# An attention kernel: each head's tokens sorted by hash bucket, so that most score blocks need no coefficient multiply

**Profiler page.** The page is one execution under the profiler, slowest core; times in us unless marked ns, Lnnn a source line. Parts: engine busy times, 40 slices in busy tenths (PEclk is TensorE's granted clock), DMA queues, the critical chain, the costliest instruction groups (busy, mean ns, idle before and its releaser), DMA issues.

```text
span 5710.5 us, 134787 instructions
## 1 busy us (share of the span) xinstructions
PE 5193.0 (91%) x46928; PEld 2226.8 (39%) x46928; DVE 4935.6 (86%) x5634; ACT 4614.1 (81%) x4259; POOL 2117.8 (37%) x3905
## 2 busy tenths in 40 slices
PE   6757999999999999999999999999999999999898
PEld 3432333333333333333333333333333333333366
DVE  6658989998989999899989898998989898989833
ACT  1117989898989989898989898998989898999811
POOL 2213433333434444443433343443444343444211
PEclk7768999999999999999999999999999999999978
DMA  2234444444443444444444444344444444443200
GB/s 67 75 92 112 122 115 120 118 121 118 120 116 106 119 116 123 115 120 118 120 118 120 116 120 116 106 119 114 120 116 122 115 120 118 120 119 100 75 26 33
DMA packets 278575, 620.79 MB, mean 109 GB/s; under 512 B 159395, under 2 KB 198396, under 8 KB 267516
## 3 DMA queue, kind: packets, MB, share of 16 engines
q0 software_dynamic: 81920, 469.83, 27.1%
q1 hardware_dynamic: 195900, 141.36, 11.6%
HBM read 569.13 MB, written 41.94 MB: 107 GB/s over the span
## 4 chain that ended last, share of the span: by engine, by line
PE 76%; issue 11%; DVE 10%; POOL 2%; ACT 0%; DMA 0%; DVEq 0%; POOLq 0%; SPq 0%
PE psum L789 33%; PE psum L759 15%; PE psum L768 14%; DVE work L1107 5%; PE psum L792 4%; PE psum L776 3%; PE psum L777 3%; DVE coeff_sb L1055 1%; PE psum L849 1%; PE psum L843 1%; DVE k_op L1040 1%; PE psum L831 1%; DVE work L880 1%; PE psum L852 1%; POOL work L507 0%
## 5 line engine op out<-in xcount | busy, mean ns | idle before, releaser
L1107 DVE TENSOR_TENSOR work<-psum,coeff 128x1024 f32<-128x1024 f32 (+1 forms) x4096 | 4283.6, 1086 | 401.4 <-PE psum L768 239.1
L649 ACT ACTIVATE work<-work 128x1792 f32<-128x1792 f32 x2048 | 3476.2, 1697 | 304.4 <-DVE work L1107 205.2
L789 PE MATMUL psum<-work,v_op 128*32 128x512 f32 x16384 | 2216.3, 609 | 54.4 <-issue 23.0
L759 PE MATMUL psum<-q_op,k_op 128*128 128x512 f16 x4096 | 1230.2, 382 | 299.6 <-DVE work L1107 229.7
L565 POOL TENSOR_TENSOR pace<-pace 1x1 f32<-1x1 f32 x2048 | 423.8, 207 | 2752.4 <-ACT work L647 2418.2
L647 ACT ACTIVATE work<-psum 128x512 f32<-128x512 f32 x2048 | 1190.3, 581 | 103.5 <-PE psum L777 99.9
L543 POOL DMA_INDIRECT coeff<-coeff_rows,row_of x1024 | 1034.3, 1010 | 271.7 <-POOL pace L565 114.1
L792 PEld LDWEIGHTS psum<-work,v_op 128*32 128x32 f32 x16384 | 550.3, 111 | 1228.2 <-issue 1227.7
L768 PE MATMUL psum<-q_op,k_op 128*128 128x512 f16 (+1 forms) x4096 | 1028.1, 333 | 0.0
L789 PEld LDWEIGHTS psum<-work,v_op 128*32 128x32 f32 x16384 | 331.4, 108 | 999.5 <-issue 940.3
L792 PE MATMUL psum<-work,v_op 128*32 128x64 f32 x16384 | 622.4, 220 | 0.0
(11 more groups left out here) (121 smaller groups left out, 1928.2 us busy)
## 6 DMA issues: line engine op xcount, KB each, us to landing
codes<-code_rows SPq DMA_DIRECT2D x32, 1024.0 KB
k_op<-q_parts SPq DMA_DIRECT2D x128, 128.0 KB
q_op<-q_parts SPq DMA_DIRECT2D x128, 128.0 KB
nu_b<-nu_rows SPq DMA_DIRECT2D x32, 512.0 KB
coeff<-coeff_rows,row_of POOLq DMA_INDIRECT x1024
v_rows<-work SPq DMA_DIRECT2D x16, 512.0 KB, 3.0
q_parts<-work SPq DMA_DIRECT2D x32, 256.0 KB, 3.2
q_near_parts<-work SPq DMA_DIRECT2D x32, 256.0 KB, 3.4
```

The source lines that it names most:

```text
L649: act.activation(work[:, n % P_SLOTS, 0:MULT], work[:, n % P_SLOTS, 0:MULT], ACT.Exp, scale=SCORE).then_inc(probs_ready, 1)
L759: mm = pe.matmul(x_pair[:, j * BANK:(j + 1) * BANK], k_op[odd][:, t * P:(t + 1) * P], q_op[odd][:, q0:q0 + BANK], start=True, stop=True)
L789: pe.matmul(acc[half][32 * j:32 * (j + 1), :], v_op[odd][:, t, :], probs[:, j, :, :], start=(t == 0), stop=False, tile_position=(0, 32 * j))
L1107: dve.tensor_tensor(work[:, n % P_SLOTS, q0:q0 + width], tile, coeff[:, t % C_SLOTS, half * MULT + q0:half * MULT + q0 + width], ALU.mult) ...
```

**Starting point.**

- median of 3 runs: 5732.82 us (5713.94 to 5735.61)
- profiled execution: 5712.65 us, span 5710.5 us
- busy: PE / DVE / ACT / POOL: 5193.0 (91%) / 4935.6 (86%) / 4614.1 (81%) / 2117.8 us (37%)
- mean granted TensorE clock: 0.956
- DMA: 278,575 packets, 620.79 MB
- chain that ended last: PE 76%, issue 11%, DVE 10%, POOL 2%

**Task.**

```python
q = (x @ Wq.T + bq).reshape(B, S, H, Dh)          # keys are the queries
v = (x @ Wv.T + bv).reshape(B, S, H, Dh)
qa = jnp.concatenate([q, jnp.ones((B, S, H, 1), q.dtype)], axis=-1)
bits = (jnp.einsum('bshe,en->bshn', qa, hyperplanes) >= 0).astype(jnp.int32)
buckets = jnp.einsum('bshn,n->bsh', bits, 2 ** jnp.arange(NH, dtype=jnp.int32))
scores = jnp.einsum('bhsd,bhtd->bhst', q, q) / jnp.sqrt(jnp.float32(E))
same = (b_hs[:, :, :, None] == b_hs[:, :, None, :]).astype(scores.dtype)
attn = jax.nn.softmax(scores * (NB - 2 + same), axis=-1)
out = jnp.einsum('bhst,bhtd->bhsd', attn, v)
```

**Modification.** Within a head, tokens are now taken in the order of their buckets. The first stage stores one payload row of 256 bytes for each token and head (query in high and low fp16 parts, value, bucket code, shift). For each pair of heads VectorE counts tokens by bucket (equality rows, running sums) and TensorE turns this into each token's rank. GpSimd scatters the payload rows to their ranks in HBM, one indirect DMA for each 128 tokens, two heads' worth a pair; SyncE loads them back, as values and by a transposing DMA as operand rows. Results are stored in sorted order and gathered back by rank, again 32 indirect DMAs a head. The row-by-row coefficient fetch is gone.

A head is now 8 chunks of 512 queries, each of 8 steps; a step is four key tiles against the chunk, 2048 columns as two units of 1024, in three PSUM slots of two banks. Key tiles of other chunks can share a bucket with the chunk's queries only at its two edge buckets; extra contraction rows, masked to these buckets, add the nearer coefficient, so ScalarE takes the exponential straight from PSUM. Only the chunk's own four key tiles (one in every second step) are still multiplied by a coefficient on VectorE, 512 columns in place. VectorE makes the masked key and query rows for the next chunk during the current one. Nothing is computed twice in the scores, and the short second value matmuls are gone; each column group of the value matmuls now takes a key tile of its own, and four small matmuls fold the groups at the end of a chunk. On TensorE the two units of scores of step n + 2 come in a row, then the values of step n.

```diff
+PAY = 128
+V_AT, E_AT = 32, 64
+SHIFT, MINUS_NU, CODE, NU = 112, 113, 114, 115
+LEFT, RIGHT, OWN = 0, 1, 2
+
+X_SLOTS, P_SLOTS = 3, 4
+SLOT_OF = [u % X_SLOTS for u in range(UNITS - 1)] + [1]
+LAST_USE = [max(w for w in range(-UNITS, u) if SLOT_OF[w % UNITS] == SLOT_OF[u]) for u in range(UNITS)]
+SCATTERS = 4
+HALF_RANK = 2048.0
...
+def key_tiles(c, step):
+
+    others = [t for t in range(TT) if t // DIAG != c]
+    own = [t for t in range(TT) if t // DIAG == c]
+    at = step // 2 * 7 + step % 2 * 4
+    if step % 2:
+        return [others[at], own[step // 2], others[at + 1], others[at + 2]]
+    return others[at:at + 4]
+
+
+def side(c, t):
+    return OWN if t // DIAG == c else LEFT if t // DIAG < c else RIGHT
...
+    pay_rows = nc.dram_tensor("pay_rows", (HEADS, TOKENS, PAY + 8), UINT16).ap()[:, :, 0:PAY]
+    pay_sorted = nc.dram_tensor("pay_sorted", (SEQ, PAY), UINT16).ap()
+    att_sorted = nc.dram_tensor("att_sorted", (SEQ, DH), FP32).ap()
...
-                sp.dma_start(v_rows[bass.ds(g * GROUP, GROUP), :].rearrange("(k p) c -> p k c", p=P), v_sb).then_inc(v_stored, 16)
-                for part in range(2):
-                    sp.dma_start(q_parts[part, :, bass.ds(g * GROUP, GROUP)].rearrange("(f p) s -> p f s", p=P), q16[part]).then_inc(q_stored, 16)
-                    sp.dma_start(q_near_parts[part, :, bass.ds(g * GROUP, GROUP)].rearrange("(f p) s -> p f s", p=P), q16_near[part]).then_inc(q_stored, 16)
+                sp.wait_ge(pay_ready, g * 2 + 2)
+                for k in range(SUB):
+                    sp.dma_start(pay_rows[:, bass.ds(g * GROUP + k * P, P), :].rearrange("h p c -> p h c"), staged[:, k, :, :].bitcast(UINT16)).then_inc(pay_stored, 16)
...
+            def load_payload(q):
+                sp.dma_start(payload[:, :, :].bitcast(UINT16), pay_at(*head_of(q)).rearrange("(i p) c -> p i c", p=P)).then_inc(pay_in, 16)
...
+            def turn_payload(odd, done):
+
+                for i in range(SCATTERS):
+                    sp.wait_ge(scattered[i], done * (16 * TT // SCATTERS))
+                rows = pay_sorted.rearrange("(i p) c -> p i c", p=P)
+                sp.dma_start(v_op[:, odd, :, 0:DH].bitcast(UINT16), rows[:, :, V_AT:V_AT + 2 * DH]).then_inc(head_in[odd], 16)
+                sp.dma_start(key_code16[:, odd, :].bitcast(UINT16), rows[:, :, CODE], allow_slow_non_contiguous=True).then_inc(head_in[odd], 16)
+                sp.dma_start_transpose(turned_pay[:, odd, :].bitcast(UINT16), pay_sorted).then_inc(t_in[odd], 16)
+
+            def widen_codes(odd, nth, done):
+
+                sp.wait_ge(t_in[odd], nth * 16 + 16)
+                sp.dma_start(side_rows[odd], turned_pay[CODE:NU + 1, odd, :]).then_inc(side_kept, 16)
+                sp.wait_ge(side_kept, done * 16)
+                sp.dma_start(codes[:, odd, :], side_rows[odd][0:1, :].broadcast_to((P, SEQ))).then_inc(head_in[odd], 16)
+
+            def load_queries(odd, c, also=None):
+
+                par, cols = c % 2, slice(c * BANK, (c + 1) * BANK)
+                hi_lo = turned_pay[0:2 * DH, odd, cols]
+                for i in range(2):
+                    if i and also:
+                        also()
+                    sp.dma_start(queries[2 * DH * i:2 * DH * (i + 1), par, :, :], hi_lo.unsqueeze(1).broadcast_to((2 * DH, 3, BANK))).then_inc(base_in[par], 16)
...
+            sp.wait_ge(set_up, 1)
+            turn_payload(0, 1)
+            widen_codes(0, 0, 1)
+            load_payload(1)
+            key_base(0, turned_pay[:, 0, :], key_base_in[0])
+            load_queries(0, 0)
+            with sp.Fori(0, PAIRS) as pair:
+                for g in range(PAIR_CHUNKS):
+                    odd, c = g // CHUNKS, g % CHUNKS
+                    h = pair * 2 + odd
+                    sp.wait_ge(exp_done, pair * UNITS + (g * CHUNK_UNITS + 4))
+                    if c < CHUNKS - 1:
+                        load_queries(odd, c + 1, (lambda: sp.wait_ge(rank_psum, pair + 1)) if g == 1 else None)
+                    else:
+                        load_queries(1 - odd, 0)
+                        key_base(0, turned_pay[:, 1 - odd, :], key_base_in[0])
...
+                    if c == 3:
+                        turn_payload(1 - odd, h + 2)
+                    if c == 4:
+                        widen_codes(1 - odd, pair + odd, h + 2)
+                    if c == 5:
+                        load_payload((h + 2) & (ALL_HEADS - 1))
...
+            def scatter(odd):
+                for t in range(TT):
+                    pool.indirect_dma_start(pay_sorted, bass.IndirectOffsetOnAxis(rank_put[:, odd, t:t + 1], 0),
+                                            payload[:, t, :].bitcast(UINT16), None).then_inc(scattered[t % SCATTERS], 16)
+
+            def gather(done, h, odd):
+
+                pool.wait_ge(att_kept, done * 16 + 16)
+                pool.wait_ge(att_added, done)
+                settle(1)
+                for t in range(TT):
+                    pool.indirect_dma_start(att_tok[:, t, :], None, att_sorted,
+                                            bass.IndirectOffsetOnAxis(rank_get[:, odd, t:t + 1], 0)).then_inc(gathered[t % SCATTERS], 16)
+                for i in range(SCATTERS):
+                    pool.wait_ge(gathered[i], done * (16 * TT // SCATTERS))
...
-            def fetch_coefficients(odd, t):
-
-                pool.indirect_dma_start(coeff[:, t % C_SLOTS, :], None, coeff_rows[odd],
-                                        bass.IndirectOffsetOnAxis(row_of[odd][:, t:t + 1], 0)).then_inc(coeff_in[t % C_SLOTS], 16)
-
...
-                    act.wait_ge(masked_ready, pair * STEPS + (n + 1))
-                    act.activation(work[:, n % P_SLOTS, MULT:], x_masked[n % 2], ACT.Exp, scale=FAR * SCORE).then_inc(masked_exp, 1)
-                    act.wait_ge(scaled, pair * (2 * STEPS) + (2 * n + 4))
-                    act.activation(work[:, n % P_SLOTS, 0:MULT], work[:, n % P_SLOTS, 0:MULT], ACT.Exp, scale=SCORE).then_inc(probs_ready, 1)
+                    for half in range(2):
+                        u = 2 * n + half
+                        if n % 2 and half == 0:
+                            act.wait_ge(diag_done, pair * (STEPS // 2) + (n // 2 + 1))
+                        else:
+                            act.wait_ge(filled, pair * UNITS + (u + 1))
+                        act.activation(work[:, n % P_SLOTS, half * UNIT:(half + 1) * UNIT], x_slot[SLOT_OF[u]], ACT.Exp,
+                                       scale=FAR * SCORE).then_inc(exp_done, 1)
...
+            def fill(pair, u):
+
+                n = u // 2
+                odd, c, step = n // HEAD_STEPS, n % HEAD_STEPS // CHUNK_STEPS, n % CHUNK_STEPS
+                if step == 0 and u % 2 == 0:
+                    pe.wait_ge(prep_ready, pair * PAIR_CHUNKS + (n // CHUNK_STEPS + 1))
+                pe.wait_ge(exp_done, pair * UNITS + (LAST_USE[u] + 5))
                 for j in range(2):
-                    q0 = half * HALF + j * BANK
-                    mm = pe.matmul(x_pair[:, j * BANK:(j + 1) * BANK], k_op[odd][:, t * P:(t + 1) * P], q_op[odd][:, q0:q0 + BANK], start=True, stop=True)
-                mm.then_inc(pair_ready, 1)
-
...
+                    t = key_tiles(c, step)[u % 2 * 2 + j]
+                    mm = pe.matmul(x_slot[SLOT_OF[u]][:, j * BANK:(j + 1) * BANK], keys[:, c % 2, t * P:(t + 1) * P],
+                                   queries[:, c % 2, side(c, t), :], start=True, stop=True)
+                mm.then_inc(filled, 1)
 
             def values(pair, n):
 
-                odd, t, half = place(n)
-                if t == 0:
-                    pe.wait_ge(acc_free, pair * 4 + (odd * HALVES + half + 1))
-                pe.wait_ge(probs_ready, pair * STEPS + (n + 1))
-                pe.wait_ge(masked_exp, pair * STEPS + (n + 3))
-                probs = work[:, n % P_SLOTS, 0:HALF].rearrange("p (a j r) -> p j a r", j=4, r=32)
-                near = work[:, n % P_SLOTS, HALF:].rearrange("p (a j r) -> p j a r", j=4, r=32)
-                for j in range(4):
-                    pe.matmul(acc[half][32 * j:32 * (j + 1), :], v_op[odd][:, t, :], probs[:, j, :, :],
-                              start=(t == 0), stop=False, tile_position=(0, 32 * j))
-                for j in range(4):
-                    mm = pe.matmul(acc[half][32 * j:32 * (j + 1), BANK - EXPD // 4:], v_op[odd][:, t, :], near[:, j, :, :],
-                                   start=False, stop=(t == TT - 1), tile_position=(0, 32 * j))
+                odd, c, step = n // HEAD_STEPS, n % HEAD_STEPS // CHUNK_STEPS, n % CHUNK_STEPS
+                if step == 0:
+                    pe.wait_ge(acc_free, pair * PAIR_CHUNKS + (n // CHUNK_STEPS + 1))
+                pe.wait_ge(exp_done, pair * UNITS + (2 * n + 6))
+                for j, t in enumerate(key_tiles(c, step)):
+                    mm = pe.matmul(acc[c % 2][32 * j:32 * (j + 1), :], v_op[:, odd, t, :], work[:, n % P_SLOTS, j * BANK:(j + 1) * BANK],
```

(146 more changed lines are left out.)

762 lines of the change are left out of this document (391 added, 371 removed).

**Effect.** Run time went up by 2.7%.

The changed kernel took 5882.64 us (median of 4, 5880.52 to 5891.18) against 5730.69 us: 1.0273 times the time of before, with a 95% interval of 1.025 to 1.0297. It is slower by 2.7%.

What follows compares the result with a forecast made beforehand. ScalarE was taken as nearest to the bound, with 2.10 us a step: loop 4300 + other stages 797 + added sorting 130 + query-load stalls 160 = 5387 us. Predicted 5390 us, 8 in 10 within 5140 to 5740.

Steps and rivals of the forecast that it cites:

- all else: Outside the attention loop: 797 us for the other stages as before, plus 130 us added for sorting and storing.
- ScalarE's work per step: Attention loop: with 256 columns fewer, two activations of 1024 columns at about 1.03 us each, a step 2.06 us.
- TensorE's work per step: Attention loop: four score matmuls at 0.25 us each and values of 1.07 us, at most 2.07 us a step.
- The forecast of 2.10 us a step: Attention loop: ScalarE's 2.06 us with some handshake, 2.10 us a step, so 4300 us for the loop.
- VectorE's long multiplies leave the path; what replaces them is short and mostly early.: Attention loop, VectorE: long multiplies stop setting the step, and their short replacements were given no time of their own.
- The count of tokens: Sorting: a count placed before the loop, with scatters, transposing load and first preparation; no separate time given.
- The added cost around the loop: Count, 32 scatters, transposing load, unhidden first preparation before the loop, and first-stage row stores: 130 us added.
- the short rows cost the first stage time: First stage: 131,072 stored rows of 256 bytes take about 440 us of all engines, 28 us a group.
- Stalls of the query loads: Attention loop: bursts of some 25,000 short packets a head hold up query loads, 5 us a head, 160 us.
- The feared slower case: Attention loop: bursts delay the next chunk's queries 20 us a head, 640 us, giving 5870 us; slower overall had chance 0.12.
- TensorE's clock: TensorE, idle more often, might be granted less: 0.73 with gaps against 0.98 in the loop; called a smaller chance.

**Why the prediction was wrong.**

The kernel was forecast at 5390 us, faster by 6%, and took 5883 us, slower by 2.7%. The main cause is a hand-over inside the attention loop. In every second step one unit of scores has to pass from TensorE by way of VectorE to ScalarE, it is late on both legs, and ScalarE is idle for most of the multiply itself. ScalarE stood 936 us for this in the profiled run. With VectorE's multiply taken out, and one load of each head made plain for all these trials, the kernel took 5496 us in place of 5874.

Term by term: the loop was put at 4300 us and stalls in it at 160, and it took 4888; all else was put at 797 + 130 us and took 990. Of the 588 us that the loop lies above 4300, the hand-over accounts for 355 (4876 us with the multiply, 4521 without), and some 220 lie mainly at the ends of head pairs and behind the count of tokens, where the kernel without the multiply stands too.

- **ScalarE's work per step: right, and even better than said.** The two activations of a step were put at 2.06 us. Four in a row take 3.77 us, so a step needs 1.89 us of ScalarE. But ScalarE was no longer what set the step, which took 2.39 us in the mean.
- **TensorE's work per step: right.** At most 2.07 us was forecast for four score matmuls and the values. Without VectorE's multiply a chunk of 8 steps takes 16.63 us, 2.08 us a step with the folding of the sums. The forecast of 2.10 us a step holds inside the chunks of a kernel in which VectorE hands over nothing; its whole loop takes 2.21 us a step.
- **The step that failed: "VectorE's long multiplies leave the path; what replaces them is short and mostly early."** It put the cost of the new short operations, and of the multiply that stays, on the path at nothing. The replacements were never added up. In 600 us of the loop, some 32 chunks, VectorE has 1079 operations and is busy 473 us: about 34 operations and 15 us a chunk, as much as ScalarE (478 us). Nor are they early: between the first and the second multiply of a chunk stand eight operations and a wait; with the multiply itself that is 5.13 us, where ScalarE needs a new one each 3.77 us. With mask and key rows for one of seven other key blocks only, the kernel took 5641 us, 233 us less. With the copy of the sums moved behind the key rows, and no work taken away, it took 5791 us, 83 us less. The multiply itself is the larger part: by an estimate from the trace, of ScalarE's 936 us some 520 pass while it runs, 246 while the filled unit waits for VectorE, and 137 before TensorE has filled it.
- **TensorE's order was not weighed at all.** With both units of scores in a row and then the values, the slot of the unit to be multiplied stands free for 0.67 us in the median, 1.58 us where the folding comes too, before TensorE begins to fill it. With the values put between the two units the kernel took 5661 us, 213 us less and 1% faster than before the change. Together with few key rows this gives 5497 us, the time without any multiply; so two causes meet in the one hand-over, and neither alone explains it. In both of these kernels TensorE is busy almost without a break inside the chunks, so it sets the pace that is left.
- **The count of tokens: priced only ahead of the loop.** It also runs inside the loop for each next pair, eight running sums of 1.28 us, nearly all ahead of one chunk's four multiplies, where the gaps are up to 3.39 us. Without it the kernel took 5664 us, 210 us less, of which some 24 us may have come before the loop. The removals overlap, so these gains are not to be added.
- **The ends of head pairs: left out.** 2048 steps were taken at one time for all. Without the multiply a chunk takes 16.6 us in most places, but 21.8 us at the start of a pair and 19.4 at its end, and 22.0 and 18.7 us for the fourth, with the count, and the fifth (medians): about 16.5 us a pair, 265 us in all, for which 2.10 us a step left some 45. In the kernel before, the loop was only some 20 us longer than 2048 steps of 2.40 us.
- **The added cost around the loop: too small.** 130 us was forecast, and the traces show 214: 80 in the first stage, 82 between it and the loop, and 52 behind the loop, where the last head's results are stored, fetched back by 32 indirect DMAs and added. This tail was forgotten. That the short rows cost the first stage time was seen rightly: stored with 4 KB in a row in place of 256 bytes the kernel took 5810 us, 64 us less. The Trainium skill, page "DMA: Bandwidth & Descriptors", section "Specifications", names 512 B as the least transfer for full rate; the traces agree in direction, with a DMA share of 0.73 for the short pieces and 0.26 for the same bytes in long ones, and no run here tried sizes between 256 bytes and 4 KB.
- **Stalls of the query loads, 160 us: did not happen.** From 2000 to 2600 us no wait of VectorE or TensorE for a query or key load is in the list of waits, although the core moved over a million packets in the whole execution. The feared slower case, in which these loads hold up the loop, was wrong too: the kernel became slower by another mechanism, and that its 5870 us lie near the measured time is chance. Replacing the transposing load by a plain one moved the time by 9 us, within the spread.
- **TensorE's clock: next to no part in it.** The granted clock was 0.99 over the loop, before and after. It dips where a pair of heads ends, to 0.91 in 2145 to 2165 us; what part this has in the longer chunks there was not tried.

What stays open: the pieces of the 82 us between the first stage and the loop were read from the trace (a count of 12.6 us, 32 scatters of about 1.25 us each, the transposing load and a first preparation that nothing hides) and not tried one by one. Why the first chunk of a pair takes 5 us longer is open. Not tried either: how fast the kernel would be with all rows kept and both orders mended; no count together with another change; and more lead for the multiply, by another division of PSUM or another place of the own key tile, though the multiply's own 0.70 us is the largest part of the wait.

**What to carry to other kernels.**

When a change takes a long operation off an engine and gives it many short ones, add the short ones up, and then lay them between two hand-overs of the engine in program order: an engine that is idle 20% of the time can still be late at each hand-over. Count the length of the handed-over operation itself too: if its unit is filled just before it is needed, the next engine stands while it runs. Where a unit passes through three engines, let each do that unit first and its other work behind it. A saving per step must be carried to the engine that is next in line, here TensorE's 2.08 us a step that is left without VectorE. What the loop loses at the ends of head pairs, and the setup and the tail of a new data layout, belong in the sum.

**What the runs showed of the hardware.**

- A running sum over 128x512 fp16 takes VectorE 1.28 us, against 0.43 us for a product of two such tiles (L1195). The Trainium skill, page "DVE: opcode table, instruction layouts, handler registers and perf-mode slots", section "6. Datapath and trigger behaviour", says that this scan runs at half throughput. The factor here is three, against this one product (the scan also reads a broadcast fp32 operand); what makes up the rest is not shown.
- A lone exponential of 128x1024 from PSUM shows 1.03 us, but four in a row take 3.77 us, 0.94 us each: a mean of single records overstates a chain.
- Storing 512 KB in pieces of 256 bytes took 11.3 us to landing (median), in rows of 4 KB 4.2 us, and SyncE needed 8.8 us to issue four such stores, against 2.9 us.
